# Two-layer decoder on one core: new job order and banks in the first cross-attention, signs by VectorE, feed-forward loads behind its first batch

## The diff under test

Signs: the comparison of a piece moves from GpSimd to VectorE, which now waits for the load itself, and each store stands in the list right behind its turn.

Cross-attention: one flat list in place of the eight groups, with the jobs in another order; the banks are written out job by job, in place of being dealt by place; the maximum is taken in two instructions of two heads each, and the exponentials of the first two heads wait for the first alone.

Feed-forward: the seven loads go into a job "ahead" at the end of the first batch, which SyncE does once TensorE has filled the last up of that batch; in the first batch the two maxima of FP8 weights stand at m = 13 and 15; the first batch has no column sum, and the last batch does that eighth beside its own.

The diff, without the unchanged lines; of the self-attention's list only the lines that hold a store:

```diff
...
-        (("pt", 3, 1), -1), (("exp", 1, 0), 0), (("pt", 0, 0), 0), (("q", 1), 0), (("sstore", 0), 0),
-        (("max", 3, 0), 0), (("fin", 0), -1), (("sload", 0), 1), (("scale", 2, 1), 0), (("sstore", 1), 0),
-        (("sstore", 2), 0), (("av", 1), 0), (("scale", 3, 0), 0)]
+        (("rec", 3, 1), -1), (("k", 1), 0), (("score", 0, 1), 0), (("sturn", 0), 0), (("sstore", 0), 0),
+        (("rec", 1, 1), 0), (("score", 2, 0), 0), (("max", 2, 0), 0), (("sturn", 1), 0), (("sstore", 1), 0),
+        (("scale", 2, 1), 0), (("scale", 2, 0), 0), (("pt", 1, 1), 0), (("sturn", 2), 0), (("sstore", 2), 0),
...
-                    eng.wait_ge(signs.positive, plan.done("staken", b, "stake", *a))
+                    n, = a
+                    count = plan.done("staken", b, "stake", n)
+                    eng.wait_ge(signs.loaded, 16 * count)
+                    if (done := plan.done("full", *((b, "sturn", n - 1) if n else (b.plus(-1), "sturn", 2)))) is not None:
+                        eng.wait_ge(full, done)
+                    eng.tensor_scalar(sign_of[:, :], sign_raw[:, :], 0.0, None, ALU.is_gt).then_inc(signs.positive, 1)
+                    eng.wait_ge(signs.positive, count)
...
-                if kind == "stake":
-                    n, = a
-                    eng.wait_ge(signs.loaded, 16 * plan.done("staken", b, "stake", n))
-                    if (done := plan.done("full", *((b, "sturn", n - 1) if n else (b.plus(-1), "sturn", 2)))) is not None:
-                        eng.wait_ge(full, done)
-                    eng.tensor_scalar(sign_of[:, :], sign_raw[:, :], 0.0, None, ALU.is_gt).then_inc(signs.positive, 1)
...
-    def unit(u):
-        return [(("score", u), 0), (("max", u), 0), (("exp", u), 0)]
-    def turned(u, shift=0):
-        return [(("pt", u, kt), shift) for kt in range(QT)]
-    def ready(u):
-        return [(("rec", u), 0), (("scale", u), 0)]
-        [(("ql", 0), 0), (("qt", 1), 0), *turned(7, -1), *unit(0), (("q", 0), 1), (("ql", 1), 0), *ready(0)],
-        [*unit(1), (("qn", 0), 1), (("av", 3), -1), *ready(1), *turned(0), (("kt", 1), 0), (("v", 0), 0), (("kl", 1), 0)],
-        [*unit(2), (("v", 1), 0), *ready(2), *turned(1), (("out", 0), -1)],
-        [*unit(3), (("out", 1), -1), (("fin", 0), -1), (("av", 0), 0), *ready(3), *turned(2), (("yt",), 1), (("load",), 2)],
-        [*unit(4), (("k", 0), 1), (("fin", 1), -1), *ready(4), *turned(3), (("k", 1), 1)],
-        [*unit(5), (("kn", 0), 1), (("av", 1), 0), *ready(5), *turned(4)],
-        [*unit(6), (("kn", 1), 1), (("q", 1), 1), *ready(6), *turned(5)],
-        [(("score", 7), 0), (("kt", 0), 1), (("max", 7), 0), (("exp", 7), 0), (("qn", 1), 1), (("av", 2), 0), (("kl", 0), 1),
-         *ready(7), *turned(6), (("xt", 0), 2), (("xt", 1), 2), (("qt", 0), 1)]]
-    steps = [((s, *job), shift) for s, jobs in enumerate(order) for job, shift in jobs]
+        (("qt", 1), 0), (("pt", 7, 0), -1), (("pt", 7, 1), -1), (("ql", 0), 0), (("score", 0), 0), (("max", 0), 0),
+        (("exp", 0), 0), (("rec", 0), 0), (("q", 0), 1), (("av", 3), -1), (("score", 1), 0), (("max", 1), 0),
+        (("exp", 1), 0), (("ql", 1), 0), (("rec", 1), 0), (("scale", 0), 0), (("pt", 0, 0), 0), (("v", 0), 0),
+        (("pt", 0, 1), 0), (("kt", 1), 0), (("score", 2), 0), (("max", 2), 0), (("exp", 2), 0), (("scale", 1), 0),
+        (("v", 1), 0), (("qn", 0), 1), (("pt", 1, 0), 0), (("out", 0), -1), (("pt", 1, 1), 0), (("rec", 2), 0),
+        (("score", 3), 0), (("kl", 1), 0), (("fin", 0), -1), (("yt",), 1), (("max", 3), 0), (("scale", 2), 0),
+        (("exp", 3), 0), (("out", 1), -1), (("av", 0), 0), (("rec", 3), 0), (("pt", 2, 0), 0), (("pt", 2, 1), 0),
+        (("score", 4), 0), (("max", 4), 0), (("k", 0), 1), (("exp", 4), 0), (("load",), 2), (("scale", 3), 0),
+        (("pt", 3, 0), 0), (("pt", 3, 1), 0), (("score", 5), 0), (("rec", 4), 0), (("max", 5), 0), (("kn", 0), 1),
+        (("exp", 5), 0), (("rec", 5), 0), (("k", 1), 1), (("av", 1), 0), (("scale", 4), 0), (("scale", 5), 0),
+        (("kn", 1), 1), (("pt", 4, 0), 0), (("pt", 4, 1), 0), (("score", 6), 0), (("max", 6), 0), (("pt", 5, 0), 0),
+        (("pt", 5, 1), 0), (("exp", 6), 0), (("rec", 6), 0), (("q", 1), 1), (("kt", 0), 1), (("score", 7), 0),
+        (("scale", 6), 0), (("max", 7), 0), (("fin", 1), -1), (("exp", 7), 0), (("rec", 7), 0), (("av", 2), 0),
+        (("qn", 1), 1), (("pt", 6, 0), 0), (("scale", 7), 0), (("pt", 6, 1), 0), (("xt", 1), 2), (("qt", 0), 1),
+        (("xt", 0), 2), (("kl", 0), 1)]
+    steps = [((0, *job), shift) for job, shift in order]
...
-    turn = bank_turns([(job[0], *job[2:]) for job in slots[1] if job[0] in ring])
+    banks = [
+        [
+            ("v", 0), ("pt", 3, 1), ("pt", 6, 0), ("xt", 0), ("out", 1), ("pt", 5, 1), ("pt", 1, 0), ("kt", 0),
+            ("qt", 0), ("q", 0), ("pt", 2, 0)],
+        [
+            ("pt", 4, 0), ("q", 1), ("pt", 7, 1), ("pt", 0, 0), ("v", 1), ("k", 1), ("xt", 1)],
+        [
+            ("qt", 1), ("av", 3), ("av", 2), ("pt", 0, 1), ("av", 0), ("k", 0), ("av", 1), ("pt", 5, 0), ("pt", 1, 1)],
+        [
+            ("out", 0), ("pt", 2, 1), ("yt",), ("pt", 3, 0), ("pt", 7, 0), ("kt", 1), ("pt", 4, 1), ("pt", 6, 1)]]
+    turn = {job: n for n, jobs in enumerate(banks) for job in jobs}
-                "lowered": {"ql": 1, "kl": 1}, "score": {"score": 1}, "max": {"max": 1}, "shift": {"max": 1}, "exp": {"exp": 1},
+                "lowered": {"ql": 1, "kl": 1}, "score": {"score": 1}, "max": {"max": 2}, "shift": {"max": 1}, "exp": {"exp": 1},
...
-                    eng.wait_ge(maxed, plan.done("max", b, "max", u))
+                        if r % 2 == 0:
+                            eng.wait_ge(maxed, plan.done("max", b, "max", u) - 1 + r // 2)
-                    eng.tensor_reduce(nmax[:, u, :], g.S[:, :, 0:MAIN], AX.X, ALU.max, negate=True).then_inc(maxed, 1)
+                    for pair in (slice(0, 2), slice(2, 4)):
+                        eng.tensor_reduce(nmax[:, u, pair], g.S[:, pair, 0:MAIN], AX.X, ALU.max, negate=True).then_inc(maxed, 1)
-        jobs = []
+        jobs, peaks = [], (4, 8) if prev else (13, 15)
-            if m in (4, 8):
-                jobs.append(("wmax", 0, (m - 4) // 4))
+            if m in peaks:
+                jobs.append(("wmax", 0, peaks.index(m)))
-                    jobs.append(("wload", 1, (m - 4) // 4))
-        return jobs + [("wsum", 0)]
+                    jobs.append(("wload", 1, peaks.index(m)))
+        return jobs + ([("wsum", 0, 1)] if prev else [("ahead", 0)]) + ([] if nxt else [("wsum", 0, 0)])
-            for dst, source in prefetch.loads:
-                eng.dma_start(dst, source).then_inc(prefetch.loaded, 16)
+                if job[0] == "ahead":
+                    eng.wait_ge(full, plan.done("full", b, "up", HT - 1))
+                    for dst, source in prefetch.loads:
+                        eng.dma_start(dst, source).then_inc(prefetch.loaded, 16)
-                    part = b.columns(1, 0, D // B)
+                    part = b.columns(1, 0, D // B) if a[0] else slice(0, D // B)

...
```

More of the change, by code:

```diff
@@ L232, in grouped_slots @@
     return [slot(c) for c in range(B)], tail
-def bank_turns(order):
     short = next(len(order) - 3 * k for k in range(4) if (len(order) - 3 * k) % 4 == 0)
@@ L291, in self_attention_0 @@
+        (("max", 0, 1), 0), (("pt", 3, 0), -1), (("exp", 0, 1), 0), (("rec", 0, 1), 0), (("scale", 3, 1), -1),
+        (("av", 2), -1), (("scale", 0, 0), 0), (("sload", 1), 0), (("pt", 3, 2), -1), (("score", 1, 0), 0),
+        (("max", 1, 0), 0), (("pt", 3, 1), -1), (("exp", 1, 0), 0), (("pt", 0, 0), 0), (("q", 1), 0),
         (("score", 1, 1), 0), (("scale", 0, 1), 0), (("max", 1, 1), 0), (("rec", 1, 0), 0), (("exp", 1, 1), 0),
         (("av", 3), -1), (("stake", 1), 0), (("pt", 0, 1), 0), (("pt", 0, 2), 0), (("sload", 2), 0), (("v", 0), 0),
-        (("rec", 1, 1), 0), (("score", 2, 0), 0), (("max", 2, 0), 0), (("sturn", 1), 0), (("scale", 1, 0), 0),
@@ L294, in self_attention_0 @@
-        (("exp", 2, 0), 0), (("v", 1), 0), (("rec", 2, 0), 0), (("out", 0), -1), (("pt", 1, 0), 0), (("xt", 0), 1),
-        (("score", 2, 1), 0), (("max", 2, 1), 0), (("stake", 2), 0), (("scale", 1, 1), 0), (("xt", 1), 1),
-        (("out", 1), -1), (("exp", 2, 1), 0), (("rec", 2, 1), 0), (("av", 0), 0), (("score", 3, 0), 0),
-        (("max", 3, 0), 0), (("fin", 0), -1), (("sload", 0), 1), (("scale", 2, 1), 0), (("sstore", 1), 0),
-        (("scale", 2, 0), 0), (("pt", 1, 1), 0), (("sturn", 2), 0), (("exp", 3, 0), 0), (("fin", 1), -1),
@@ L299, in self_attention_0 @@
-        (("pt", 1, 2), 0), (("k", 0), 1), (("pt", 2, 0), 0), (("score", 3, 1), 0), (("max", 3, 1), 0),
-        (("pt", 2, 1), 0), (("q", 0), 1), (("pt", 2, 2), 0), (("rec", 3, 0), 0), (("exp", 3, 1), 0),
-        (("sstore", 2), 0), (("av", 1), 0), (("scale", 3, 0), 0)]
+        (("rec", 1, 1), 0), (("score", 2, 0), 0), (("max", 2, 0), 0), (("sturn", 1), 0), (("sstore", 1), 0),
```

(8 more changed lines are left out.)

3 lines of the change are left out of this document (removed).

## What the kernel has to compute

```python
# self-attention: 16 heads of 32, causal
scores = where(ki > qi, -inf, q @ k.T / sqrt(32))
e = exp(scores - max(scores));  x = ln(x + (e @ v / (sum(e) + 1e-8)) @ wo.T)
# cross-attention: the last 16 context tokens ("dca") have weights and a softmax of their own
q = ln_head(x @ Wq + bq);  k = ln_head(y @ Wk + bk);  kd = ln_head(y_dca @ Wkd + bkd)
x = ln(x + (softmax(q @ k.T) @ v + softmax(q @ kd.T) @ vd) @ Wo + bo)
# ternary feed-forward
xq = round(127 / max|rms(x)| * rms(x)) * max|rms(x)| / 127
x = ln(x + (silu(xq @ sign(W_g).T) * (xq @ sign(W_u).T)) @ sign(W_d).T)
```

## The kernel as it stood

| what | value |
|---|---|
| three runs | 2474.4, 2479.0, 2481.1 us; median 2479.0 |
| the profiled execution | 2482.6 us, its span 2480.8 us |
| busy in the span | PE 2112.8 us (85%), PEld 1798.0, DVE 1604.9, ACT 1218.5, POOL 817.8 |
| self-attention, 44 to 460 us | 416.0 us, PE busy 387.5 |
| first cross-attention, its batches and end, 540 to 1034 us | 494.0 us, PE busy 411.6 |
| ternary feed-forward, 1034 to 1335 us | 301.0 us, PE busy 252.6 |
| later stages, 1335 to 2481 us | 1145.8 us |

### Its profile

The page is one execution under the profiler, slowest core; times in us unless marked ns, Lnnn a source line. Parts: engine busy times, 40 slices in busy tenths (PEclk is TensorE's granted clock), DMA queues, the critical chain, the costliest instruction groups (busy, mean ns, idle before and its releaser), DMA issues. The chain is left out here.

```text
span 2480.8 us, 40854 instructions
## 1 busy us (share of the span) xinstructions
PE 2112.8 (85%) x15401; PEld 1798.0 (72%) x15408; DVE 1604.9 (65%) x3643; ACT 1218.5 (49%) x3223; POOL 817.8 (33%) x834
## 2 busy tenths in 40 slices
PE   6999999368888887679997878999999999984897
PEld 5888888357777776557776768888988888872454
DVE  3666666636666665458875655567677676774798
ACT  3555555246666665223443324445555554332397
POOL 2444434366666665234442111111111112220012
PEclk8999999679999998789998989999999999997999
DMA  4111111200000000341001012224324322101001
GB/s 162 43 57 45 46 61 60 81 5 5 9 5 5 5 1 1 123 141 33 29 26 47 1 62 104 90 86 145 115 86 149 114 79 82 71 7 68 1 26 43
DMA packets 50874, 143.95 MB, mean 58 GB/s; under 512 B 4588, under 2 KB 15853, under 8 KB 45688
## 3 DMA queue, kind: packets, MB, share of 16 engines
q1 hardware_dynamic: 50680, 141.34, 16.1%
HBM read 111.95 MB, written 29.36 MB: 57 GB/s over the span
## 5 line engine op out<-in xcount | busy, mean ns | idle before, releaser
L2022 POOL TENSOR_TENSOR x_probs<-x_probs,x_total 128x512 f32<-128x512 f32 x128 | 133.2, 1041 | 588.4 <-DVE x_total L1992 588.2
L1943 ACT ACTIVATE x_probs<-x_probs,x_nmax 128x256 f32<-128x256 f32 x256 | 128.3, 502 | 259.2 <-DVE x_nmax L1982 259.2
L599 PE MATMUL banks<-x_probsT_hi,x_V_hi 128*128 128x256 f32 x512 | 159.0, 310 | 47.1 <-DVE x_probsT_lo L139 47.1
L139 DVE TENSOR_TENSOR x_probsT_lo<-banks,x_probsT_hi 128x512 fp32r<-128x512 f32 x256 | 165.1, 674 | 47.2 <-ACT x_probsT_hi L133 46.8
L599 PE MATMUL banks<-x_turned,x_wq_hi 128*128 128x256 f32 x1024 | 185.1, 282 | 9.8 <-DVE x_turned L139 9.8
L133 ACT ACTIVATE x_probsT_hi<-banks 128x512 fp32r<-128x512 f32 x256 | 143.2, 603 | 90.3 <-PE banks L1877 83.5
L897 POOL TENSOR_TENSOR x_probs<-x_probs,x_total 128x960 f32<-128x960 f32 (+1 forms) x128 | 130.4, 1040 | 161.0 <-DVE x_total L1047 161.0
L1005 ACT ACTIVATE x_probs<-banks,x_nmax 128x240 f32<-128x240 f32 x256 | 114.4, 459 | 140.3 <-DVE x_nmax L1035 140.2
L599 PEld LDWEIGHTS banks<-x_turned,x_wq_hi 128*128 128x128 f32 x1024 | 156.9, 189 | 11.0 <-DVE x_turned L139 11.0
L599 PE MATMUL banks<-x_probsT_lo,x_V_hi 128*128 128x256 f32 x512 | 153.0, 299 | 0.0
L599 PE MATMUL banks<-x_probsT_hi,x_V_lo 128*128 128x256 f32 x512 | 152.8, 298 | 0.0
(11 more groups left out here) (450 smaller groups left out, 7204.4 us busy)
## 6 DMA issues: line engine op xcount, KB each, us to landing
x_turned<-x_parked SPq DMA_DIRECT2D x24, 1536.0 KB, 6.6
x_parked<-x_turned SPq DMA_DIRECT2D x8, 1536.0 KB, 5.8
x_raw_q<-in_L_xattn_Wq_dram SPq DMA_DIRECT2D x5, 1024.0 KB, 5.3
x_raw_o<-in_L_xattn_Wo_dram SPq DMA_DIRECT2D x5, 1024.0 KB, 8.5
x_all<-in_x_dram SPq DMA_DIRECT2D x2, 2048.0 KB, 18.1
a_sign_raw<-in_L_ffn_W_g_dram SPq DMA_DIRECT2D x8, 512.0 KB, 3.7
f_parked<-a_sign_turned SPq DMA_DIRECT2D x16, 256.0 KB, 2.4
a_sign_raw<-in_L_ffn_W_u_dram SPq DMA_DIRECT2D x8, 512.0 KB, 3.8
```

Source lines behind the costliest of these rows:

```text
L139: return eng.tensor_tensor(out, in_, high.bitcast(F32), ALU.subtract)
L599: ins = eng.matmul(out, lhs, rhs, start=start and n == 0, stop=stop and n == len(steps) - 1)
L1943: ins = eng.activation(probs[t][r][:, j, :], probs[t][r][:, j, :], ACT.Exp, bias=nmax[:, t, r, j:j + 1], accum_out=total[:, t, r, j:j + 1])
L2022: eng.tensor_tensor(probs[t][r][:, :, :], probs[t][r][:, :, :], total[:, t, r, :].unsqueeze(2).to_broadcast([P, 2, S]), ALU.mult).then_inc ...
```

## Timing with the edit

New time over old: 0.9664, so faster.

The changed kernel takes 2398.7 us, the median of four runs (2394.5 to 2404.6), against 2480.1 us for the kernel before, four runs on the same chip: a ratio of 0.9664, 95% interval [0.9646, 0.9682], or 83 us less. Forecast were 58 us less, with a range that ends at 2398. The forecast started from 2479.0 us; by the measured ratio these become 2395.7, so the gain is larger than the range allowed. The profiled execution took 2395.1 us, its span 2393.3.

The account below looks back on a forecast made before the run. TensorE was taken to bound the self-attention but for 2.2 us a batch, waits between engines the cross-attention, and a load stall the feed-forward's first batch. Terms -9 - 31 - 18 = -58 gave 2421 us, range 2398 to 2454.

Parts of the forecast that it names:

- have one origin: Self-attention: TensorE's 2.2 us a batch all come from VectorE being 3.1 us late at the third sign piece.
- So I keep about 1.0 of the 2.2 us: Self-attention, signs and stores: a gain of 1.2 us in each of 8 batches, taken as -9 us, bounds 0 and -18.
- rival (d): Self-attention: VectorE waits for sign loads and its later work behind it, +59 instead of -9, 2489 us; chance 0.03.
- The 31 us: Cross-attention: 4.2 of 8.6 us of waits stay, so 4.4 us gained in 7 batches; bounds -10 and -45.
- I count nothing for the last batch and the tail: Cross-attention's end: no gain counted, since no next batch is there to fill the waits.
- the walk: Cross-attention: each engine's queue followed through one batch; TensorE waits 2.3 us before score 0 and 1.9 before score 5.
- everything else just fits: Cross-attention: no TensorE waits besides those before scores 0 and 5; the closest fits have 0.4 us to spare.
- Feed-forward: First batch: the 16.70 us stall for the FP8 weight load goes and both maxima fit; -18 us, bounds -15 and -20.
- (a): Cross-attention: the waits only move, -10 instead of -31 us, 2442 us; chance 0.25.
- (c): Self-attention: a GpSimd scale stands beside every new sign instruction, +14 instead of -9 us, 2444 us; chance 0.03.
- (e): All three stages: each removed wait stood beside another ending as late, so all terms are nothing, 2479 us; chance 0.03.
- (b): Cross-attention: it comes down to 2.2 us of waits a batch, -45 us, 2407 us; chance 0.15.

Follow-up runs that it names:

- The doses: The changed kernel with the self-attention's third sign piece compared twice or four times a batch: 0.9672 and 0.9731 of the kernel before, against 0.9664 for the changed one.
- dose3: The changed kernel with the comparison of the self-attention's third sign piece done four times in each batch: 0.9731 of the kernel before, 17 us more than the changed one.
- v_banks: The changed kernel with other PSUM banks for five cross-attention jobs, so three turns no longer share bank 0: 0.9657 of the kernel before.
- the second profile: The changed kernel itself, unedited, run and profiled again: 0.9664 of the kernel before; six cross-attention batches took 346.2 us in one profile, 340.8 in the other.
- v_sums: The changed kernel with both column sums of the feed-forward's last batch put behind its last hidden tile: 0.9647 of the kernel before.
- x0_all: The kernel before with only the cross-attention's part of the change (order, banks, maxima in pairs): 0.9818 of the kernel before, -45 us.

## Looking back

### Why the prediction was off

**What bounds the kernel: half right.** TensorE was the bound of the self-attention and waits bounded the cross-attention. But the size of the loss was read as span less busy, 2.2 us a batch, and a busy sum hides waits: the batch had 3.1 us to lose. Nor did they "have one origin": there were two.

**Self-attention: this is the step that failed.** "So I keep about 1.0 of the 2.2 us" kept it for the norm application, which did stay at 2.00 us, and for the collision at the third piece, which came (0.47 us where 0.6 was forecast). None of it reached TensorE. VectorE's delay of 3.1 us had cost TensorE 2.0, and the 1.15 us that are left cost nothing that the trace shows: TensorE's instructions follow each other without a gap. The doses show that this slack is used up just there; whether less delay would gain was not tried. The other 1.1 us was ScalarE's wait for the stored tile, a cause of its own; the prediction let it go but gave it no price. Laid product by product beside the changed kernel's, a batch of the kernel before falls behind at just these: 2.0 us at the three jobs whose waits dose3 brings back, 1.0 at and right behind the job that waits for ScalarE's exponentials. The term is -25 (8 x 3.1), not -9, and its bound of -18 was the same busy sum. The loads were no trouble: VectorE never waited for one, as rival (d) needed. (The 2.91 us that the prediction sets beside a rule on two-port modes belong to an instruction with two tensor inputs. The comparison is the nearer case: it came when the scale had 0.60 us left and took 0.47 longer.)

**Cross-attention: right batch, in part by luck, and a wrong count.** The steady batches became 4.4 us shorter (61.2 to 56.8), as forecast. The 31 us left out the ends of the stage: up to the first score it gained 1.9, batch 0 gained 7.3 and not 4.4, the last batch 6.1 (47.8 to 41.7 from its first to its last score) and the drain 3.5, of which "I count nothing for the last batch and the tail" foresaw none. There TensorE waits for each unit's own chain of maximum, exponentials and scale, and an earlier exponential shortens just that: with the pairs alone the last batch went from 47.8 to 46.4 and the drain from 27.1 to 26.3. Another part there is the clock: the drain's granted clock rose from 0.82 to 0.93, and its busy time fell by 2.2 of the 3.5 us. The drain before:

```profile
1007.50:1034.56 27.06, 18.13 (x90) 15.87 (x90) 9.35 (x21) 4.96 (x15) 4.66 (x8) 0.82 0.00 0
```

The two waits that the walk named are there: before score 5 1.68 us (forecast 1.9, though its own terms give 1.8), and on the way to score 0 2.69 (forecast 2.3). Their places were right, and so was the limit behind them: once the bank is free, GpSimd's chain holds score 0 (v_banks). But "everything else just fits" did not hold: 1.78 us at four places. That the batch still came out is luck, and lies in the forecast's second omission, the clock: the walk let all products run at one speed. Of the 4.4 us a batch, only 2.6 are idle time (8.8 to 6.2 us, not to 4.2); the rest is busy time, at a mean clock of 0.98 instead of 0.96. In the second profile, at 0.94, a batch gained 3.5 us, almost all of it idle time, and the whole stage 38.5.

**Feed-forward: right, but for one hidden item.** The stall went, the maxima came without a wait, and the first two batches gained 18.2 us. The second column sum was not hidden: the five steps of down products end 1.56 us before the hidden tile, and the stage's end came 1.8 us later. v_sums put the sums where they are hidden.

**Rivals.** (a), (c), (d) and (e) are refuted: the stage gained 38 us and more, not 10; two of the three comparisons stood alone (0.68 us); VectorE waited for no load; and all three terms are there; (b) had the right size of the stage (45 us), for another reason: 6.2 us of waits stay in a batch, not 2.2, and the ends of the stage gave the rest.

### What to carry to other kernels

Price a wait by the batch's length with and without it, not by span less busy time, and give each stalled engine a price of its own, even where the stalls stand side by side: here two delays on two engines added up, 2.0 and 1.1 us. Count the first and the last batch apart: they have no neighbour's work to cover their waits. A shorter chain (a maximum in two halves) pays there and in the others alike. Before an order is changed for one wait, follow the queue behind it: two waits taken away here came back, about equal in size, one step later on GpSimd. And where a stage has many short waits, one profile is not enough: here two executions of one kernel, at clocks of 0.98 and 0.94, differed by 5 us in six batches.

### What the runs showed of the hardware

The clock was not expected to matter in the cross-attention. TensorE's granted clock falls to its lower level, 1.2 GHz, inside its batches, behind pairs of short waits. Five stretches of 3 us of the changed kernel, from 660 us:

```profile
660.00:663.00 3.00, 3.00 (x28) 2.86 (x26) 2.25 (x8) 2.76 (x12) 2.92 (x2) 1.00 0.00 0
663.00:666.00 3.00, 0.73 (x5) 0.42 (x4) 2.09 (x4) 2.44 (x5) 3.00 (x4) 1.00 0.00 0
666.00:669.00 3.00, 2.78 (x16) 2.52 (x16) 0.69 (x1) 2.25 (x5) 2.34 (x3) 0.68 0.02 5
669.00:672.00 3.00, 3.00 (x21) 2.40 (x21) 2.56 (x6) 1.44 (x5) 1.27 (x1) 0.76 0.00 0
672.00:675.00 3.00, 3.00 (x21) 2.73 (x20) 1.09 (x5) 2.57 (x10) 0.95 (x1) 1.00 0.00 0
```

TensorE worked 0.73 of 3 us while it waited for bank 0; then the clock is 0.68 and 0.76, a mean of part full speed and part 1.2 GHz, and full again. The same waits do not always do it: in the batch from 692 us it kept 1.00, and in the second profile of the same kernel, as in x0_all, a second fall came in each batch, on the products of the keys' second weights. That tile's products in the changed kernel, in its second profile and in x0_all (ns, least, median, most):

```profile
L596 PE MATMUL banks<-x_wdk_lo,x_ydT_hi x16: 393/398/628, 482.3 to 875.8; 128*128 128x512 f32 x16
```

```profile
L596 PE MATMUL banks<-x_wdk_lo,x_ydT_hi x16: 394/628/632, 478.3 to 878.3; 128*128 128x512 f32 x16
```

```profile
L599 PE MATMUL banks<-x_wdk_lo,x_ydT_hi x16: 393/629/632, 502.5 to 902.5; 128*128 128x512 f32 x16
```

The Trainium skill (TensorE: Matmul & The Clock Gate, A second HAM failure mode: psum-queue depth-cycling) says that a kernel which goes round PSUM banks and idles briefly between groups of products can lose its clock and regain it again and again; this trace agrees, with the 0.68 and 0.76 right behind two waits for one bank. What decides whether a given wait brings a fall stays open: no run here kept the waits and moved the clock alone.
